# All qkv projections of a fused attention tower made ahead of its attention loop

**Profile.** The page is one execution under the profiler, slowest core; times in us unless marked ns, Lnnn a source line. Parts: engine busy times, 40 slices in busy tenths (PEclk is TensorE's granted clock), DMA queues, the critical chain, the costliest instruction groups (busy, mean ns, idle before and its releaser), DMA issues.

```text
span 463.6 us, 9656 instructions
## 1 busy us (share of the span) xinstructions
PE 393.9 (85%) x4008; PEld 194.9 (42%) x4008; DVE 215.7 (47%) x619; ACT 289.3 (62%) x372; POOL 34.6 (7%) x39
## 2 busy tenths in 40 slices
PE   6699897600097899999999999999999999969986
PEld 5467796500033332223323343233353323349762
DVE  4576767910058310026448426548426348314751
ACT  1145362000177699999989969989969989910421
POOL 4300030100011100000003000002000002000200
PEclk9999988955569899999999999999999999976999
DMA  8000014446204220010000010000000000000002
GB/s 268 12 2 0 2 21 51 49 49 181 68 13 111 62 58 1 2 35 3 1 1 2 1 37 2 3 0 4 1 1 1 1 1 3 1 6 0 1 1 45
DMA packets 8145, 12.81 MB, mean 28 GB/s; under 512 B 2840, under 2 KB 6560, under 8 KB 8096
## 3 DMA queue, kind: packets, MB, share of 16 engines
q1 hardware_dynamic: 8096, 12.13, 11.7%
HBM read 7.95 MB, written 4.19 MB: 26 GB/s over the span
## 4 chain that ended last, share of the span: by engine, by line
PE 69%; DMA 14%; DVE 6%; ACT 5%; issue 3%; SPq 2%; POOL 0%; DVEq 0%; ACTq 0%
PE ps L662 27%; PE ps L637 17%; DMA line_dram<-line 10%; PE ps L723 4%; PE ps L704 3%; PE ps L448 3%; ACT prob L1416 3%; PE ps L712 2%; PE ps L522 2%; PE ps L874 2%; DMA parts_dram<-parts 2%; SPq L323 1%; DMA Ks<-parts_dram 1%; PE ps L690 1%; DMA Qs<-parts_dram 1%
## 5 line engine op out<-in xcount | busy, mean ns | idle before, releaser
L1416 ACT ACTIVATE prob<-ps 128x1024 f32<-128x1024 f32 x256 | 240.3, 1073 | 71.2 <-PE ps L637 70.4
L662 PE MATMUL ps<-prob,vals 128*9 128x256 f32 (+6 forms) x2512 | 159.9, 345 | 0.0
L637 PE MATMUL ps<-Qs,Ks 51*128 51x512 bf16 x512 | 101.5, 392 | 43.8 <-DMA Qs<-parts_dram 37.4
L1242 DVE TENSOR_TENSOR prob<-prob,strip 128x384 f32<-128x384 f32 (+6 forms) x100 | 65.6, 677 | 76.1 <-ACT prob L1416 75.3
L637 PEld LDWEIGHTS ps<-Qs,Ks 51*128 51x128 bf16 x512 | 25.9, 93 | 138.4 <-ACT prob L1416 51.9
L662 PEld LDWEIGHTS ps<-prob,vals 128*9 128x9 f32 x2512 | 40.8, 89 | 62.6 <-issue 53.1
L448 PE MATMUL ps<-pack_early 128*128 128x128 f32 x258 | 37.9, 309 | 6.4 <-DMA pack_early<-in_early 4.4
L448 PEld LDWEIGHTS ps<-pack_early 128*128 128x128 f32 x258 | 36.4, 223 | 7.6 <-DMA pack_early<-in_early 4.4
L432 POOL TENSOR_TENSOR wn<-wn,s 128x512 f32<-128x512 f32 x15 | 15.4, 1044 | 262.3 <-DVE s L1158 262.3
L1104 DVE COPY osb<-ps 128x512 f32<-128x512 f32 x8 | 5.5, 691 | 60.4 <-PE ps L662 60.4
L1406 ACT ACTIVATE wn<-wn 128x512 f32<-128x512 f32 x14 | 9.2, 655 | 23.1 <-DVE wn L1150 23.1
(11 more groups left out here) (228 smaller groups left out, 332.9 us busy)
## 6 DMA issues: line engine op xcount, KB each, us to landing
line_dram<-line SPq DMA_DIRECT2D x1, 2040.0 KB
parts_dram<-parts SPq DMA_DIRECT2D x12, 128.0 KB, 3.0
strip<-line_dram SPq DMA_DIRECT2D x1, 1528.0 KB, 7.2
Qs<-parts_dram SPq DMA_DIRECT2D x8, 96.0 KB
Ks<-parts_dram SPq DMA_DIRECT2D x8, 96.0 KB
pack_msg<-in_msg SPq DMA_DIRECT2D x1, 682.0 KB, 6.3
pack_ffn<-in_ffn SPq DMA_DIRECT2D x1, 612.0 KB, 7.3
xT<-in_ids SPq DMA_DIRECT2D x2, 256.0 KB, 4.6
```

What stands on the lines that cost most here:

```text
L637: t = mm(bank(2 * pr + i), Ks[r, J // 4, pair, J % 4 * P:(J % 4 + 1) * P], Qs[r, c % 2, pair, :], start=True, stop=True)
L662: t = mm(ps[32 * j:32 * j + VW, 6 + g, lo:hi], vals[:, kind, J, h, :], prob[:, s, j % 2, lo:hi], start=(n == first[grp] and lo == 0), stop ...
L1242: v.tensor_tensor(prob[:, s % PROBS, :, lo:hi], prob[:, s % PROBS, :, lo:hi], strip[:, h:h + 2, x0:x0 + hi - lo], ALU.mult).then_inc(S["ba ...
L1416: a(prob[:, s % PROBS, :, :], ps[:, 2 * pr:2 * pr + 2, :], ACT.Exp).then_inc(S["exp_done"], 1)
```

**Starting point.**

| | before |
|---|---|
| time, median of 3 runs | 466.91 us |
| time of the profiled execution | 465.36 us |
| its span in the profile | 463.6 us |
| PE busy | 393.9 us (85%) |
| ACT busy | 289.3 us (62%) |
| DVE busy | 215.7 us (47%) |
| POOL busy | 34.6 us (7%) |
| mean granted TensorE clock | 0.925 of full speed |
| sync queue's wait for `line_dram`, until 107.74 us | 43.7 us |

**Computes.**

```python
h = _L0_tok_ref(x, ...)                       # (1, 2048, 64)
h = h + _L0_attn_ref(_layernorm(h, axis=-1), ...)
h = h + _L0_ffn_ref(_layernorm(h, axis=-1), ...)

def _L0_attn_ref(x, qkv_w, qkv_b, proj_w, proj_b, rpb_table):
    Bw, Nw, Cd = x.shape
    nh = rpb_table.shape[1]
    dh = Cd // nh
    scale = dh ** (-0.5)
    qkv = (x @ qkv_w + qkv_b).reshape(Bw, Nw, 3, nh, dh)
    q, k, v = (qkv[:, :, 0], qkv[:, :, 1], qkv[:, :, 2])
    attn = jnp.einsum('bnhd,bmhd->bhnm', q * scale, k)
    ...
    attn = jax.nn.softmax(attn + bias[None], axis=-1)
    out = jnp.einsum('bhnm,bmhd->bnhd', attn, v).reshape(Bw, Nw, Cd)
    return out @ proj_w + proj_b
```

**Patch.** The projections of spans 1 to 3 (turning, projecting, splitting) are taken out of the loop's steps and placed behind that of span 0, ahead of the loop, on all three engines that take part. The bfloat16 parts have a place for each of the four spans in place of two that alternate, so ScalarE no longer waits for stores of parts before it writes new ones. The order of the sync queue's transfers is the same.

```diff
-        parts = sb("parts", [P, 2, 3, SPAN], BF16)
+        parts = sb("parts", [P, SPANS, 3, SPAN], BF16)
...
-        QKV_AT = [None, 1, 4, 7]
...
-                    sp.dma_start(parts_dram[c, part].rearrange("d s e h t -> (s e h) d t"), parts[:, c % 2, part, :]
+                    sp.dma_start(parts_dram[c, part].rearrange("d s e h t -> (s e h) d t"), parts[:, c, part, :]
...
@@ block.tensor
             rows_turned(0)
             qkv(0)
             keep_clock(7, 34)
+            for c in range(1, SPANS):
+                rows_turned(c)
+                qkv(c)
...
             def under(n):
 
-                for c in range(1, SPANS):
-                    if n == QKV_AT[c]:
-                        rows_turned(c)
-                    if n == QKV_AT[c] + 1:
-                        qkv(c)
-
...
@@ block.vector
-                a, r_, pt = qk[:, c % 2, :], rest[:, c % 2, :], parts[:, c % 2, :, :]
+                a, r_, pt = qk[:, c % 2, :], rest[:, c % 2, :], parts[:, c, :, :]
...
             bf16_parts(0)
             first_norm(range(4, TILES))
+            for c in range(1, SPANS):
+                bf16_parts(c)
...
             def under(n):
 
-                for c in range(1, SPANS):
-                    if n == QKV_AT[c] + 2:
-                        bf16_parts(c)
...
@@ block.scalar
                 if c >= 2:
                     act.wait_ge(S["parts_ok"], c - 1)
-                    for name in ("parts_out", "parts_out1", "parts_out2"):
-                        act.wait_ge(S[name], 16 * (c - 1))
                 a(qk[:, c % 2, :], bank(5), ACT.Copy, scale=W["qk_scale"]).then_inc(S["qk_ok"], 1)
-                a(parts[:, c % 2, 0, :], bank(5), ACT.Copy, scale=W["qk_scale"]).then_inc(S["qk_ok"], 1)
+                a(parts[:, c, 0, :], bank(5), ACT.Copy, scale=W["qk_scale"]).then_inc(S["qk_ok"], 1)
...
             rows_turned(0)
             qkv(0)
+
+            for c in range(1, SPANS):
+                rows_turned(c)
+                qkv(c)
...
-                    for c in range(1, SPANS):
-                        if n == QKV_AT[c]:
-                            rows_turned(c)
-                        if n == QKV_AT[c] + 1:
-                            qkv(c)
```

**Outcome.** The edit saved 3.2% of the run time.

The kernel after takes 451.99 us (median of 4 runs, 450.28 to 452.58) against 467.32 us before (median of 4, 465.7 to 467.97): a ratio of 0.9677, 95% interval 0.9651 to 0.9704. That is 15.3 us less. Timed once more with the last experiments, it took 452.31 us against 467.83 us, ratio 0.9681 (0.9637 to 0.9725).

The account below looks back on a forecast made before the run. TensorE and ScalarE were taken to share the loop's limit, 0.92 us per half step. The first stretch falling from 31.5 to 19.0 us saves 12.5 us, less about 0.5 us: forecast 454.9 us, range 451.0 to 458.5.

Parts of the forecast that it names:

- The idle time ahead of the loop takes the projections for free: Ahead of the attention loop: three turns, projections and splits fit in TensorE's 37.43 us idle; first load hardly moved.
- The sum over the first half steps of the loop: First exponential to half step 18: 3.8 us, 6.0 us with the slow four, then 9.2 us; 19.0 instead of 31.5 us.
- Nothing later swallows the gain: Rest of the loop: no slack to swallow the saving, as it runs at the same 0.92 us cadence to the end.
- 0.5 us to be given back: Ahead of the loop: second span's stores underway while first span's Qs and Ks land, estimated to cost about 0.5 us.
- The forecast saving of 12.0 us: Whole kernel: 12.5 us saved in the loop's first half steps, about 0.5 us taken back, giving 454.9 us.
- The rival, that the loop without its projections would not bring the clock up: Loop start: no clock rise at 135 us, some 24 further half steps at 1.51 us, costing 14 us; chance of slower 0.03.
- the prediction had 14: Sync queue: second span's stores issued right behind the first span's loads, some 14 us earlier, so the 3.98 us wait vanishes.

Follow-up runs that it names:

- loads late: The kernel after, with the sync queue holding back the second span's stores and loads until 7 half steps of scores are done: 458.71 us, ratio 0.9852 to before.
- both costs: The kernel after, with TensorE's projection work issued again unread in the loop and the second span's stores held until 11 half steps of scores: 467.99 us, ratio 1.0015.
- work repeated: The kernel after, with TensorE's transposes and matmuls of three projections issued once more at their old loop steps, results unread: 457.99 us, ratio 0.9837 to before.

**Why the prediction was right, and where its size was off.**

The change makes the kernel 15.3 us faster (467.32 to 451.99 us, ratio 0.9677). The cause: the projections of the last three spans left a stretch of the loop where TensorE's time lies on the path to the end, for idle time ahead of the loop in which TensorE waited for transfers anyway, and the second span's keys, which depended on one of them, no longer came late. With TensorE's part of the projections put back into the loop alone, the kernel took 457.99 us, 0.984 of the kernel before beside it; with the transfers held back alone, 458.71 us, 0.985; so each undoes about half of the gain. With both it took 467.99 us, the time of the kernel before on that chip (467.83 us), though with a wait for the keys of 5.86 us, 1.9 us longer than in the one trace of before. The larger buffer by itself changed nothing (465.42 against 465.67 us).

- **The idle time ahead of the loop takes the projections for free.** Right. TensorE's wait there shrank from 37.43 to 16.56 us, and the first score started at 125.48 instead of 125.66 us. In a second trace of the kernel after it started at 126.86 us, so it wanders by more than the change could have moved it.
- **The sum over the first half steps of the loop** (each half of a loop step, with one exponential on ScalarE). Right to 0.1 us: 19.0 us was forecast from the first exponential to half step 18, as four in 3.8 us, four at 1.51 and ten at 0.92 us. The trace after has 145.0 - 126.1 = 18.9 us, made up in just that way: 9.7 us to half step 8 and 9.2 us from there. Before it was 31.5 us.
- **Nothing later swallows the gain.** Right: behind half step 20, by which the slow stretches are over in both, the two profiled executions take 303.9 and 303.8 us.
- **0.5 us to be given back, as early stores run beside the first loads.** Not shown. From the `strip` load's issue to the first score, four executions with the early stores took 18.3 to 19.2 us, and four without 17.9 to 18.7 us.
- **The forecast saving of 12.0 us (466.91 to 454.9), against 15.3 measured.** The term most in question is what the kernel before pays behind the wait for `Ks`. I read it from one execution, in which the clock was back at 2.4 GHz 3.4 us after TensorE had started again, and only two half steps ran at 1.51 us. In an execution of the same loop with only a larger buffer that took 9.7 us: four half steps and a whole projection were slow, and the first 20 half steps took 35.6 instead of 33.4 us. The missing 3.3 us add up so: the profiled execution of before took 465.36 us, less than each of its timed runs (from 465.7 us up; median 467.32 us), which makes 2.0 us; that of after took 452.5 us, 0.5 us above its median; 0.5 us was given back and did not show; and the two profiled executions differ by 12.9 us where the sum had 12.5. That the slower clock behind the wait makes up all of the 2.0 us is not shown. Over 26 runs of before on two chips, nine of the eleven above 467 us have a mean clock of 0.915 to 0.923, and all 15 others 0.926 to 0.933, which fits it.
- **The rival, that the loop without its projections would not bring the clock up.** It did not happen: the clock rose at about 135.0 us before and 135.6 us after. Scores and values alone kept TensorE busy for all 5.00 us from 130 to 135 us.

How the saving splits: of the 12.7 us that the first 20 half steps lost between the two traces, the wait for the keys is 4.0 us and the slow clock behind it about 1.5 us (an estimate: 3.3 us more in the four half steps behind the wait, less the 1.8 us that the last projection adds there at the fast clock, as in the kernel that only repeats the work). The remaining 7.2 us are the three projections: 2.4 us for the first, at the slow clock, 2.4 us each for the others. The Trainium skill (TensorE: Matmul & The Clock Gate, Part 1) has the array's clock at 1.2 GHz after idle time and at 2.4 GHz after sustained work. The traces agree: 0.50 after the wait of 3.98 us, 1.00 later.

The late keys themselves were a chain of transfers that began with a projection. The stores of the second span's parts were issued at 136.41 us before and at 120.53 us after, some 16 us earlier where the prediction had 14; the load of its `Ks` at 144.73 and 128.64 us. The first score that needs them started at 152.04 us before, behind a wait of 3.98 us, and at 142.47 us after, behind none.

**What to carry to other kernels.**

Look at what a piece of filler work feeds before you put it into a busy loop: here 5.5 of 12.7 us were not its own time, but came from its product, which had to go through HBM and was back too late, with a slow clock behind the wait. An idle stretch ahead of a loop that waits for transfers is free room for work whose inputs are already there; find it by the first instruction's idle time and by when the inputs of the moved work were ready. When one profiled execution holds a wait behind which the clock falls, do not take the length of the slow time from that execution alone. When two costs measured one at a time don't add up to both together, compare the traces part by part before calling it an interaction: here the run with both had a longer wait because it was set so.

**What the runs showed of the hardware.**

- After idle time, the time that TensorE's granted clock stays at 0.50 differs a lot between executions, under nearly the same work. Behind the wait for `Ks` it was 3.4 us (before, wait of 3.98 us) and 9.7 us (larger buffer alone, 4.12 us), and 5.9 us (loads late, 3.86 us) and 5.3 us (both costs, 5.86 us). From the first score of the loop it was 9.3 us before, 10.1 and 8.7 us in the two traces after and 6.9 us in the run with the work repeated. A half step costs 1.51 instead of 0.92 us while it lasts, and a projection (without its transposes) about 3.6 us (154.89 to 158.50 us, larger buffer alone) instead of 1.9 us (132.84 to 134.74 us, work repeated).
- The way through HBM and back is long against its issue: from the issue of the stores of one span's parts to the first score on the keys loaded back it took 13.3 us (133.50 to 146.79) and 13.2 us (139.64 to 152.87) in the two runs that held the stores back, with all parts ready beforehand.
- At the fast clock, TensorE alone takes about 0.88 us for a half step (scores at 135.60, 136.48 and 137.36 us in the run with the work repeated), and the unbroken loop 0.92 us, with ScalarE busy for 5.00 of 5.00 us. By the difference, 0.04 us for each half step, a small part of the work in the loop can be caught up afterwards (an estimate), and the rest is paid in full.
